# Filling the gathered tile with each table's last row, and a bound on the gathers

## The edit

ScalarE loads the last row of each table, repeated over all 128 partitions, and copies it into every unit's buffer, eight units before the first weights' rounding, four before the first unit's rounding and four after it. Each pair of gathers waits for its unit's fill. The gathers carry a bound of rows - 2, so that an id which was clamped to the last row is skipped and its place keeps what the fill put there.

```diff
+        end_row = sb("end_row", [P, 2, HALF])
...
+                pool.wait_ge(filled, k + 1)
                 for s in range(S):
                     t = (k // 2) * S + s
                     pool.indirect_dma_start(
                         out=x[:, k, s, :], out_offset=None, in_=TABLES[k % 2],
                         in_offset=bass.IndirectOffsetOnAxis(ap=row_ids[:, k % 2, t:t + 1], axis=0),
+                        bounds_check=TABLES[k % 2].shape[0] - 2, oob_is_err=False,
                     ).then_inc(x_landed[k], 16)
...
         @block.scalar
         def _(act):
+            for table in range(2):
+                rows = TABLES[table].shape[0]
+                act.dma_start(end_row[:, table, :], TABLES[table][rows - 1:rows, :].to_broadcast([P, HALF])).then_inc(end_row_landed[table], 16)
             act.preload_act_table(ACT.Relu)
+
+            def fill(k):
+
+                if k < 2:
+                    act.wait_ge(end_row_landed[k], 16)
+                nc.scalar.activation(x[:, k, :, :], end_row[:, k % 2:k % 2 + 1, :].to_broadcast([P, S, HALF]), ACT.Copy).then_inc(filled, 1)
+
+            for k in range(8):
+                fill(k)
             act.wait_ge(w1_landed, 16)
...
+            for k in range(8, 12):
+                fill(k)
             hi_of(0)
+            for k in range(12, UNITS):
+                fill(k)
             act.wait_ge(w2_landed, 16)
```

More of the change, by code:

```diff
@@ L118, in recommender @@
         ids_landed = [sem("user_ids_landed"), sem("item_ids_landed")]
+        end_row_landed = [sem("user_end_row_landed"), sem("item_end_row_landed")]
+        filled = sem("filled")
         vec_landed, w1_landed = sem("vec_landed"), sem("w1_landed")
```

## What the kernel has to compute

```python
# r_user: 2048 ids in 72..499949, user_emb has 62500 rows of 256
# r_item: 2048 ids in 13..99986,  item_emb has 12500 rows of 256
ue = user_emb[user]
ie = item_emb[item]
x0 = jnp.concatenate([ue, ie], axis=-1)
x1 = x0 * (x0 @ cw1)[:, None] + x0
x2 = x0 * (x1 @ cw2)[:, None] + x1
h = jax.nn.relu(x0 @ dW1 + db1)      # 512 -> 256
h = jax.nn.relu(h @ dW2 + db2)       # 256 -> 128
h = jax.nn.relu(h @ dW3 + db3)       # 128 -> 64
out = jnp.concatenate([x2, h], axis=-1) @ Wo + bo
```

## The kernel as it stood

| what | value |
|---|---|
| timed, median of 3 (lowest, highest) | 69.61 us (69.51, 70.44) |
| profiled execution, span | 98.3 us |
| TensorE busy | 66.3 us (68%) |
| VectorE, ScalarE busy | 34.7 us, 29.2 us |
| GpSimd busy | 32.1 us (33%) |
| gather queue: packets, moved, share of the DMA engines | 1536, 4.20 MB, 40.9% |
| chain that ended last: TensorE, "issue", DMA | 56%, 27%, 7% |

### One profiled run, no edit

One profiled execution on the slowest core, in us unless ns is written; L12 is line 12 of the kernel. 1 busy time (PEld: TensorE's weight loads), 2 busy tenths in 40 slices (PEclk: granted clock), 3 DMA queues, 4 the chain that ended last, 5 costly groups with the idle time before them and its releaser, 6 DMA issues.

```text
span 98.3 us, 1403 instructions
## 1 busy us (share of the span) xinstructions
PE 66.3 (68%) x541; PEld 55.8 (57%) x541; DVE 34.7 (35%) x87; ACT 29.2 (30%) x59; POOL 32.1 (33%) x38
## 2 busy tenths in 40 slices
PE   3990896406800400002699999999999999999961
PEld 3990795306600300002459878978879788887741
DVE  4324032002002100003047439368375493664751
ACT  5040324004000000000082176273561844627140
POOL 2578777777777777770000000000000000000000
PEclk9999579965597555555555999999999999999999
DMA  0676889799998989898880000000000000000000
GB/s 6 191 144 90 102 83 107 82 90 95 92 83 87 95 93 98 83 98 92 97 88 7 0 0 0 7 0 0 0 10 0 0 0 0 3 7 0 0 0 3
DMA packets 3098, 5.00 MB, mean 51 GB/s; under 512 B 1285, under 2 KB 2068, under 8 KB 3092
## 3 DMA queue, kind: packets, MB, share of 16 engines
q0 software_dynamic: 1536, 4.20, 40.9%
q1 hardware_dynamic: 1556, 0.72, 2.8%
HBM read 4.91 MB, written 0.01 MB: 50 GB/s over the span
## 4 chain that ended last, share of the span: by engine, by line
PE 56%; issue 27%; DMA 7%; POOL 6%; ACT 1%; DVE 1%
PE h1p L385 11%; PE tp L369 8%; PE h1p L386 8%; PE h1p L390 8%; POOL x L174 6%; DMA x<-L_rec_user_emb,row_ids 6%; PE dot_bank L420 5%; PE h_bank L431 3%; PE h_bank L402 3%; PE dot_bank L440 3%; PE h_bank L405 2%; PE h_bank L403 2%; DMA ids<-r_user 2%; PE dot_bank L445 1%; PE h_bank L489 1%
## 5 line engine op out<-in xcount | busy, mean ns | idle before, releaser
L187 ACT ACTIVATE xT_hi<-tp 128x512 fp32r<-128x512 f32 x16 | 9.6, 598 | 47.7 <-remote 30.1
L385 PE MATMUL h1p<-xT_hi,w_hi 128*128 128x256 f32 x64 | 20.1, 333 | 4.6 <-issue 4.6
L386 PE MATMUL h1p<-xT_hi,w_lo 128*128 128x256 f32 x64 | 18.2, 303 | 0.0
L402 PE MATMUL h_bank<-h_hi,w_hi 128*128 128x256 f32 x16 | 5.7, 358 | 18.4 <-issue 18.4
L385 PEld LDWEIGHTS h1p<-xT_hi,w_hi 128*128 128x128 f32 x64 | 13.4, 209 | 7.7 <-issue 7.7
L174 POOL DMA_INDIRECT x<-L_rec_item_emb,row_ids x16 | 16.1, 1004 | 4.9 <-issue 4.9
L174 POOL DMA_INDIRECT x<-L_rec_user_emb,row_ids x16 | 15.3, 956 | 6.3 <-issue 4.6
L266 DVE TENSOR_TENSOR xT_lo<-tp,xT_hi 128x512 fp32r<-128x512 f32 x16 | 11.1, 692 | 17.7 <-issue 8.9
L293 DVE TENSOR_SCALAR h_hi<-h1p,neg_b 128x256 fp32r<-128x256 f32 x16 | 7.6, 477 | 22.2 <-remote 20.9
L402 PEld LDWEIGHTS h_bank<-h_hi,w_hi 128*128 128x128 f32 x16 | 3.2, 201 | 19.4 <-issue 19.4
L369 PE MATMUL tp<-ident,x 128*128 128x128 f32 x64 | 11.4, 307 | 3.7 <-DMA x<-L_rec_user_emb,row_ids 3.7
(11 more groups left out here) (54 smaller groups left out, 50.3 us busy)
## 6 DMA issues: line engine op xcount, KB each, us to landing
w<-L_rec_dW SPq DMA_DIRECT2D x1, 512.0 KB
x<-L_rec_user_emb,row_ids POOLq DMA_INDIRECT x16
x<-L_rec_item_emb,row_ids POOLq DMA_INDIRECT x16, 9.4
w<-L_rec_dW SPq DMA_DIRECT2D x1, 128.0 KB
vec_rows<-L_rec_db SPq DMA_DIRECT2D x2, 0.5 KB
vec_rows<-L_rec_cw SPq DMA_DIRECT2D x2, 2.0 KB
w<-L_rec_dW SPq DMA_DIRECT2D x1, 32.0 KB
ids<-r_user SPq DMA_DIRECT2D x1, 8.0 KB, 1.6
```

Source lines behind the costliest of these rows:

```text
L187: nc.scalar.activation(xT_hi[:, k, :, :], tp[k % 2][:, :], ACT.Copy).then_inc(hi_ready, 1)
L385: mm(out, w1_hi[:, wc, cols], xT_hi[:, k, c, :], start=(wc == 0), stop=False)
L386: mm(out, w1_lo[:, wc, cols], xT_hi[:, k, c, :], start=False, stop=False)
L402: mm(h2p, w2_hi[:, c, :], h1_hi[:, b % 2, c, :], start=(c == 0), stop=False)
```

## A guess before measuring

The prediction took TensorE to bound the kernel once inputs flow, so only the start could shorten: from the timed 69.61 us, a gain of 0.6 to 2 us, taken as 1.4, gave 68.2 us, between 66.0 and 71.0 in 8 of 10 cases.

## Timing with the edit

The edit cost 2.5% of the run time.

| | before | after |
|---|---|---|
| timed, median (lowest to highest) | 69.79 us (69.51 to 70.44) | 71.70 us (71.17 to 71.94) |
| ratio, 95% interval | | 1.0252 (1.0186 to 1.0317) |
| span of the profiled execution | 68.1 us in a second trace | 69.8 us |

The change made the kernel about 2.5% slower; the prediction was 68.2 us, between 66.0 and 71.0, and 71.7 lies outside that range. The timed figures stand about 1.8 us above the spans. The profiled execution of 98.3 us shown ahead of the prediction was not repeated: twenty later timed executions of the unchanged kernel had spans of 67.4 to 69.4 us. A second trace of it, with a span of 68.1 us, is used here for before.

The account below looks back on a forecast made before the run.

Parts of the forecast that it names:

- the end rows land near 3.3 us: At the start: if the end rows land near 3.3, the eight fills ahead of the weight copy run to about 7.5.
- the forecast 7.5: Start, ScalarE: eight fills ahead of the weight copy end at about 7.5; the copy (1.06 us) then runs to 8.6.
- 10.8: Start, ScalarE: after the weight copy four more fills run to 10.8, where the first unit's copy starts instead of 11.46.
- 14.5: Start, ScalarE: after the last four fills the second unit's copy starts at about 14.5 instead of 15.09.
- The price of a fill: ScalarE: a pass over 512 columns takes 0.60 us.
- 0.5 to 0.8: Start, GpSimd: the first gather waits for a fill and starts 0.5 to 0.8 us later, at GpSimd's old pace.
- nearer 2: Gathers: with most transfers dropped a landing takes nearer 2 us; the third unit could come some 2.5 us earlier.
- the 1.4 us forecast: Whole start: it gains 0.6 to 2 us, taken as 1.4, hence 68.2 us.
- The feared dearer gather: GpSimd: the bound makes a gather 2.2 us instead of 1.25; 32 last 70 us, kernel near 80 us; no own chance given.
- TensorE-bound as forecast: Later rounds: TensorE repeats every 6.38 us, while four gathers to a round take GpSimd 5.0 us.
- the start's bound: Start: the chain goes through the third unit's gather, 5.45 us from issue to landing, and ScalarE's first copies.

## Afterwards

### Why the prediction was wrong

**Main cause.** The two loads of the tables' last rows made the change slower. With them replaced by a memset and all else of the change kept (skipped places then hold zeros in place of the last row), the kernel took 67.37 us against 71.70 us, so they cost 4.3 us, and the rest of the change gains 2.3 us on the 69.7 us of the kernel before. Of the 4.3 us, 1.1 to 1.5 are traffic (68.82 us with the loads running but no fill waiting for them) and 2.9 to 3.1 are the fills' waits for them; the first figure of traffic and the second of the waits go by each kernel's ratio to the kernel before timed beside it, the others by the medians. The chain that ended last in the changed kernel shows the waits (start us, us, what):

```profile
1.17 4.94 DMA end_row<-L_rec_item_emb
6.13 3.74 ACT x L195 x7
9.87 0.95 ACT w_hi L200
10.82 2.08 ACT x L195 x4
```

The late row, seven fills, the weight copy and four more fills stand on it one behind the other (L195 are the fills), up to the first unit's copy.

**The step that failed: the price of the loads.** The prediction let the end rows land near 3.3 us and gave no row for it. Each load is 128 KB, and the page after says what they took from issue to landing (issue, size, median us to landing):

```profile
w<-L_rec_dW SPq DMA_DIRECT2D x1, 512.0 KB, 5.9
x<-L_rec_user_emb,row_ids POOLq DMA_INDIRECT x16, 2.4
...
end_row<-L_rec_user_emb ACTq DMA_DIRECT2D x1, 128.0 KB, 4.1
end_row<-L_rec_item_emb ACTq DMA_DIRECT2D x1, 128.0 KB, 4.9
```

The fills began at 4.84 and, from the second on, 6.13 us. Eight fills ended at 9.87 instead of the forecast 7.5, the first unit's copy came at 12.80 instead of 10.8, the second unit's at 16.15 instead of 14.5. The price of a fill itself was near: 0.6 us each, 0.53 from start to start. (The forecast wrote 0.60 us for a pass, by which eight fills from 3.3 us would end at 8.1; its 7.5 fits the measured 0.53.) The margin was also thinner than it looked: 10.8 and 14.5 were held against 11.46 and 15.09 of the 98.3 us execution, while the second trace of the kernel before, with a span of 68.1 us, has 10.99 and 13.95. Against these even the forecast places gain only 0.2 us at the first unit and lose 0.55 at the second.

**What the sum left out: the loads delay others.** The page of the kernel before, traced again, has the same weights at 3.8 us:

```profile
w<-L_rec_dW SPq DMA_DIRECT2D x1, 512.0 KB, 3.8
x<-L_rec_user_emb,row_ids POOLq DMA_INDIRECT x16, 6.7
...
w<-L_rec_dW SPq DMA_DIRECT2D x1, 128.0 KB, 4.2
...
ids<-r_user SPq DMA_DIRECT2D x1, 8.0 KB, 1.8
```

With the loads, the first weights took 5.9 us instead of 3.8. VectorE began on the user ids at 3.70 instead of 2.53 and on the item ids at 5.04 instead of 3.05, and the first gather started at 6.46 instead of 3.41: 3 us later, where the prediction allowed 0.5 to 0.8. The loads are issued by ScalarE and the ids by SyncE. The Trainium skill says in "DMA: Bandwidth & Descriptors", section "Issuing engines are not separate DMA queues", that DMAs of different issuing engines run on the same 16 engines and interleave. The traces agree, with 1.2 us on the user ids and 2.1 us on the weights; with nothing waiting for the loads the ids were still 1.0 us late and the weights took 5.6 us.

**What was right.** Skipped transfers land sooner: 2.4 us against 6.7 (the prediction said nearer 2). Without the loads, bound and fills together gain 2.3 us, more than the 1.4 us forecast; there most of the first fills run while ScalarE would wait for weights. The feared dearer gather did not come: about 1000 ns against 947 ns, a pace of 1.30 us against 1.25, where the prediction's strongest way to slower had 2.2 us a gather. And the later rounds are TensorE-bound as forecast: they take 6.38 us in the second trace too, the figure that the prediction read, and from the sixth unit's transposes to the end all traces have 41.8 to 42.0 us.

**Where the loss stands in time.** The sum of the two traces, before against after: layer 1 starts at 13.52 instead of 11.74 (+1.8 us). From there to the third unit's transposes it takes 4.40 instead of 3.51 us (+0.9), and in that stretch the granted clock differs. In the changed kernel it falls to 0.50, the level of 1.2 GHz, at 11.5 us, when TensorE's work on the first unit ends, and stays there through the idle 2.08 us up to 13.52 and all of 14 to 18 us; TensorE had also stood idle for 2.37 us before it began that unit at 10.33. In the kernel before it is 0.50 from 10 to 13.4 us, and the same windows read (columns: us, busy time of PE, PEld, DVE, ACT, POOL, clock, DMA share, GB/s):

```profile
10.00:14.00 4.00, 4.00 (x21) 3.81 (x22) 1.02 (x2) 1.55 (x4) 2.96 (x4) 0.57 0.97 100
14.00:18.00 4.00, 3.83 (x33) 3.64 (x32) 2.15 (x5) 2.34 (x4) 3.09 (x4) 1.00 0.97 92
```

Then the wait of 1.04 us for the fifth unit's gather, which the kernel before had, is gone (-1.0). That leaves +1.7 us, and the sixth unit's transposes start 1.7 us later (27.95 instead of 26.27). The prediction saw the gathers as the start's bound in the kernel before and was right in that, but put it on the third unit, which TensorE waited only 0.17 us for; the wait was at the fifth.

**How far it is shown.** That the loads are the cause, and their split into traffic and waits, is shown by runs. With the loads kept, spreading the fills brought 71.70 down to 70.06 us: part of what the waits cost comes from the twelve fills that queue up between the late rows and the first unit's copy. That the 2.3 us gained without the loads come from the skipped transfers is argued from their landing (2.4 us, not 6.7) and from the wait of 1.04 us that is gone; no kernel without loads and without the bound was run. That the low clock makes the 0.9 us is read from one trace of each kernel and is not shown. It may cost less: without the bound, three executions at a mean clock of 0.941 to 0.945 took 70.41 to 70.84 us, like the one at 0.975 with 70.56. Why the kernel with loads and fills but no bound (70.58 us) is faster than the one with the bound stays open; the item row, 0.46 us later in the changed kernel's trace, is one candidate that was not tried.

### What to carry to other kernels

A load that a change adds at the start is not one more small load: take its landing from a load of like size (in the kernel before, the second layer's weights, 128 KB, took 4.2 us beside the gathers; the end rows took 4.1 and 4.9), and ask which loads already in flight it will slow: here the ids that open the gathers, and the first weights, which stood on the chain once no fill waited for the rows. Fills that stand in an engine's idle time are free only while what they read is there in time; behind a late load the same passes become the path. If a skip needs a default value, the gain of the skip (2.3 us here, its fills included) must be set against getting that value to all partitions (4.3 us here).

### What the runs showed of the hardware

- A gather of 128 rows of 1 KB with a bound that drops about seven rows in eight cost GpSimd about 1000 ns instead of 947 ns: the skipped ids are not cheaper to issue, only the transfers go away (0.55 MB moved instead of 4.20 MB, landing in 2.4 us instead of 6.7). The pages' line of HBM reads doesn't follow: it has 4.91 MB for the kernel before and 4.91 MB with the bound and no loads. Why, the runs don't show.
- Two 128 KB loads that repeat one 1 KB row over all partitions took 3.9 to 4.1 and 4.5 to 4.9 us beside a 512 KB load, and that load took 5.6 to 5.9 us in the four traces with them, 3.8 and 3.9 in two without.
- The time at TensorE's lower clock differed with the work at the start: in the changed kernel the clock was 0.50 from 11.5 to 18.2 us, with an idle stretch from 11.44 to 13.52 in it; in the kernel before, with no such stretch, from 10 to 13.4 us.
- The first gather began later where it also waited for a fill: in the kernel without loads the row numbers were ready at 3.00 us, behind the fill, and the gather began at 3.93; in the kernel before they were ready at 3.12 and it began at 3.41. With loads and fills but no bound the gap was 0.89 us too (5.42 to 6.31), so it isn't the bound. What fills the other 0.6 us the trace doesn't show.
